# Expert tiles of the first layer: another depth of the pipeline between TensorE, ScalarE and VectorE

## The edit

The pipeline of the stage is one tile deeper. TensorE does, between the hidden products of tile k and those of tile k+1: both expert numbers (k-2 and k+1) one after the other, down product of tile k-2, transposes of the rows of tile k+2, transpose of the hidden part of tile k-1, and then the hidden products of tile k+1. ScalarE copies the rows of tile k+2 before the hidden part of tile k-1; VectorE copies the down product two tiles behind; SyncE issues its loads six tiles ahead of its stores in program order. The number of buffers, the shapes and the arithmetic stay.

```diff
-            with sp.Fori(0, NTILE0 // 2 - 2) as q:
+            for k in range(6):
+                rows0_in(0, k, k < 2)
+            with sp.Fori(0, NTILE0 // 2 - 3) as q:
                 for u in range(2):
-                    rows0_in(q, u + 3)
+                    rows0_in(q, u + 6)
                     rows0_out(q, u)
...
-            def tile0(q, u, first=False, final=False):
-                e = expert0_of(q, u)
-                pe.wait_ge(xst_ready.sem, xst_ready.at(q, u + 1))
-                pe.wait_ge(hk_ready.sem, hk_ready.at(q, u - 1))
+            def hidden0(q, k, e):
+                pe.wait_ge(xst_ready.sem, xst_ready.at(q, k + 1))
+                pe.wait_ge(hk_ready.sem, hk_ready.at(q, k - 1))
                 for h in range(KC):
...
                 last.then_inc(gate_ready.sem, 1)
-                if not first:
-                    turn_hidden0(q, u)
-                if not final:
-                    turn_rows0(q, u + 1)
-                if not first:
-                    down0(q, u)
+            def between(q, k, old=True, older=True, rows=True, new=True):
+                e_down = expert0_of(q, k - 2) if older else None
+                e_next = expert0_of(q, k + 1) if new else None
+                if older:
+                    down0(q, k - 2, e_down)
+                if rows:
+                    turn_rows0(q, k + 2)
+                if old:
+                    turn_hidden0(q, k - 1)
+                if new:
+                    hidden0(q, k + 1, e_next)
...
-            def tile0(q, u, first=False, final=False):
-                act.wait_ge(gate_ready.sem, gate_ready.at(q, u + 1))
+            def tile0(q, k, old=True, rows=True):
+                act.wait_ge(gate_ready.sem, gate_ready.at(q, k + 1))
...
-                if not first:
-                    hidden0_kept(q, u)
-                if not final:
-                    rows0_kept(q, u + 1)
+                if rows:
+                    rows0_kept(q, k + 2)
+                if old:
+                    hidden0_kept(q, k - 1)
...
             with dve.Fori(1, NTILE0 // 2) as q:
                 for u in range(2):
                     hidden0(q, u)
-                    rows0_done(q, u)
-            rows0_done(NTILE0 // 2, 0)
+                    rows0_done(q, u - 2)
+            for k in range(2):
+                rows0_done(NTILE0 // 2 - 1, k)
```

More of the change, by code:

```diff
@@ L645, in _ @@
             sp.wait_ge(scattered, 16 * 2 * NTOK)
-            rows0_in(0, 0, True)
-            rows0_in(0, 1, True)
-            rows0_in(0, 2)
-            with sp.Fori(0, NTILE0 // 2 - 2) as q:
+            for k in range(6):
+                rows0_in(0, k, k < 2)
+            with sp.Fori(0, NTILE0 // 2 - 3) as q:
                 for u in range(2):
-                    rows0_in(q, u + 3)
+                    rows0_in(q, u + 6)
                     rows0_out(q, u)
[L653 to L656, removed]
+            for k in range(6):
+                rows0_out(NTILE0 // 2 - 3, k)
             def load_output(r):
@@ L1139, in turn_rows0, with turn_hidden0, down0 @@
                 last.then_inc(xs_turned.sem, 1)
[L1141 to L1152, removed]
+            def turn_hidden0(q, k):
+                pe.wait_ge(hk_ready.sem, hk_ready.at(q, k + 1))
+                pe.wait_ge(htt_ready.sem, htt_ready.at(q, k))
+                nc.tensor.transpose(PS[:, 6, 0:P], HTK0[k % 2], ident[:, :]).then_inc(hk_turned.sem, 1)
+            def down0(q, k, e):
+                pe.wait_ge(htt_ready.sem, htt_ready.at(q, k + 1))
+                pe.wait_ge(ys_ready.sem, ys_ready.at(q, k))
+                nc.tensor.matmul(PS[:, 7, 0:C], lhsT=HTT0[k % 2], rhs=w2[:, bass.ds(e, 1), :]
                                  .rearrange("p e n -> p (e n)"), start=True, stop=True).then_inc(y_out.sem, 1)
-            def tile0(q, u, first=False, final=False):
-                e = expert0_of(q, u)
-                pe.wait_ge(xst_ready.sem, xst_ready.at(q, u + 1))
-                pe.wait_ge(hk_ready.sem, hk_ready.at(q, u - 1))
+            def hidden0(q, k, e):
+                pe.wait_ge(xst_ready.sem, xst_ready.at(q, k + 1))
+                pe.wait_ge(hk_ready.sem, hk_ready.at(q, k - 1))
                 for h in range(KC):
-                    last = nc.tensor.matmul(PS[:, 2 + u, 0:2 * H0], lhsT=XST0[u][:, h, :],
+                    last = nc.tensor.matmul(PS[:, 2 + k % 2, 0:2 * H0], lhsT=XST0[k % 2][:, h, :],
                                             rhs=w1[:, bass.ds(e, 1), h, :].rearrange("p e n -> p (e n)"),
@@ L1164, in tile0 @@
                 last.then_inc(gate_ready.sem, 1)
-                if not first:
-                    turn_hidden0(q, u)
-                if not final:
-                    turn_rows0(q, u + 1)
-                if not first:
-                    down0(q, u)
+            def between(q, k, old=True, older=True, rows=True, new=True):
[9 more added lines that the diff above has]
+                    hidden0(q, k + 1, e_next)
+            e_first = expert0_of(0, 0)
             turn_rows0(0, 0)
-            tile0(0, 0, first=True)
-            tile0(0, 1)
+            turn_rows0(0, 1)
+            hidden0(0, 0, e_first)
+            between(0, 0, old=False, older=False)
+            between(0, 1, older=False)
             with pe.Fori(1, NTILE0 // 2 - 1) as q:
[L1175 to L1180, removed]
+                between(q, 0)
+                between(q, 1)
+            last0 = NTILE0 // 2 - 1
+            between(last0, 0, rows=False)
+            between(last0, 1, rows=False, new=False)
+            e_last = [expert0_of(last0, k) for k in range(2)]
+            down0(last0, 0, e_last[0])
+            turn_hidden0(last0, 1)
+            down0(last0, 1, e_last[1])
             pe.wait_ge(ys_ready.sem, ys_ready.at(NTILE0 // 2, 0))
@@ L1641, in rows0_kept, with hidden0_kept @@
                     .then_inc(xst_ready.sem, 1)
[L1643 to L1647, removed]
-            def tile0(q, u, first=False, final=False):
-                act.wait_ge(gate_ready.sem, gate_ready.at(q, u + 1))
-                act.wait_ge(hk_ready.sem, hk_ready.at(q, u - 1))
-                act.activation(SGT0[u], PS[:, 2 + u, H0:2 * H0], ACT.Silu).then_inc(gsilu_ready.sem, 1)
-                if not first:
-                    hidden0_kept(q, u)
-                if not final:
-                    rows0_kept(q, u + 1)
+            def hidden0_kept(q, k):
+                act.wait_ge(hk_turned.sem, hk_turned.at(q, k + 1))
+                act.wait_ge(y_out.sem, y_out.at(q, k - 1))
+                act.activation(HTT0[k % 2], PS[:, 6, 0:P], ACT.Copy).then_inc(htt_ready.sem, 1)
+            def tile0(q, k, old=True, rows=True):
+                act.wait_ge(gate_ready.sem, gate_ready.at(q, k + 1))
+                act.wait_ge(hk_ready.sem, hk_ready.at(q, k - 1))
+                act.activation(SGT0[k], PS[:, 2 + k, H0:2 * H0], ACT.Silu).then_inc(gsilu_ready.sem, 1)
+                if rows:
+                    rows0_kept(q, k + 2)
+                if old:
+                    hidden0_kept(q, k - 1)
             rows0_kept(0, 0)
-            tile0(0, 0, first=True)
+            rows0_kept(0, 1)
+            tile0(0, 0, old=False)
             tile0(0, 1)
@@ L1662, in _ @@
                 tile0(q, 1)
-            tile0(NTILE0 // 2 - 1, 0)
-            tile0(NTILE0 // 2 - 1, 1, final=True)
-            hidden0_kept(NTILE0 // 2, 0)
+            for k in range(2):
+                tile0(NTILE0 // 2 - 1, k, rows=False)
+            hidden0_kept(NTILE0 // 2 - 1, 1)
             def deltas(r, c):
@@ L2303, in hidden0, with rows0_done @@
                 dve.tensor_tensor(HTK0[u], SGT0[u], PS[:, 2 + u, 0:H0], ALU.mult).then_inc(hk_ready.sem, 1)
[L2305 to L2308, removed]
+            def rows0_done(q, k):
+                dve.wait_ge(y_out.sem, y_out.at(q, k + 1))
+                dve.wait_ge(ys_stored[k % 2].sem, ys_stored[k % 2].at(q, k // 2))
+                dve.tensor_copy(YS0[k % 2], PS[:, 7, 0:C]).then_inc(ys_ready.sem, 1)
             hidden0(0, 0)
             hidden0(0, 1)
-            rows0_done(0, 1)
             with dve.Fori(1, NTILE0 // 2) as q:
```

## The program it belongs to

```python
B, S, D = (2, 256, 256)
H = 128
E = 16
K = 2
def _gated_mlp_act(y):
    u, g = jnp.split(y, 2, axis=-1)
    return u * jax.nn.silu(g)
...
xf = x.reshape(-1, D)
scores = jax.nn.softmax(xf @ Wg.T, axis=-1)
wk, idx = jax.lax.top_k(scores, K)
cw = jnp.sum(jax.nn.one_hot(idx, E, dtype=xf.dtype) * wk[..., None], axis=1)
h = _gated_mlp_act(jnp.einsum('td,edh->teh', xf, W1))
z = jnp.einsum('te,teh,ehd->td', cw, h, W2)
ys = _gated_mlp_act(xf @ Ws1) @ Ws2
return (z + ys).reshape(x_shape)
```

## Where the time went without the edit

| what | us |
|---|---|
| median of three runs | 3289.6 (3288.32 to 3291.96) |
| the profiled execution's own time | 3289.33 |
| its span | 3287.6 |
| first hidden product of the stage begins | 534.68 |
| last copy of a down product begins | 782.04 |
| TensorE busy in the stretch 540 to 780 us | 168.44 |
| VectorE / ScalarE busy there | 55.86 / 56.75 |
| granted TensorE clock there | 1.00 |

### Its profile

How to read it: one execution, slowest core, us unless ns; L and a number is a source line. 1 busy time by engine, 2 the same in 40 slices (tenths; PEclk the granted TensorE clock), 3 DMA queues, 4 the chain that set the end, 5 groups by cost and what they waited for, 6 DMA issues and landing times. The chain is left out here.

```text
span 3287.6 us, 56013 instructions
## 1 busy us (share of the span) xinstructions
PE 2396.9 (73%) x19162; PEld 1285.0 (39%) x19163; DVE 1500.3 (46%) x3138; ACT 1272.9 (39%) x2407; POOL 326.1 (10%) x348
## 2 busy tenths in 40 slices
PE   2788813664868888778546678778887798999990
PEld 1444402442334444444334322222225454666650
DVE  2766531223467787767722165656662311111123
ACT  0233201221446666666443345545555211333320
POOL 0000043003111100110002300000000420000006
PEclk9898967997989898888777789989996799999995
DMA  8100012222656534565316522112100131111115
GB/s 229 66 0 0 0 54 90 85 85 65 187 108 132 122 89 100 113 134 124 72 40 219 164 76 62 52 52 73 53 30 0 61 118 61 46 45 46 45 42 149
DMA packets 301606, 270.37 MB, mean 82 GB/s; under 512 B 143584, under 2 KB 273776, under 8 KB 299376
## 3 DMA queue, kind: packets, MB, share of 16 engines
q1 hardware_dynamic: 288752, 233.25, 26.5%
q0 software_dynamic: 12672, 34.62, 3.6%
HBM read 145.44 MB, written 122.19 MB: 81 GB/s over the span
## 5 line engine op out<-in xcount | busy, mean ns | idle before, releaser
L2454 DVE TENSOR_REDUCE R<-PS 128x1 f32<-128x512 f32 x512 | 322.8, 685 | 166.8 <-PE PS L1370 157.1
L1859 ACT ACTIVATE R<-PS 128x512 f32<-128x512 f32 x512 | 276.2, 592 | 215.7 <-PE PS L1384 214.0
L1519 PE MATMUL PS<-EXP,R 128*128 x576 | 274.4, 599 | 0.0
L1370 PE MATMUL PS<-EXP 96*128 96x512 bf16 x512 | 191.3, 416 | 85.8 <-DVE R L2454 57.9
L2588 DVE TENSOR_TENSOR R<-R,PS 128x512 f32<-128x512 f32 x72 | 49.5, 688 | 371.8 <-PE PS L1519 371.8
L1682 ACT ACTIVATE EXP<-PS 32x512 f32<-32x512 f32 x256 | 150.3, 587 | 126.6 <-PE PS L1218 124.3
L1673 ACT ACTIVATE EXP<-PS 32x512 f32<-32x512 f32 x256 | 150.0, 586 | 94.1 <-PE PS L1197 86.3
L1384 PE MATMUL PS<-EXP 97*128 97x512 bf16 x512 | 161.8, 403 | 24.3 <-DMA EXP<-R 22.7
L1042 PE MATMUL PS<-EXP,WA 128*128 128x512 f32 x320 | 143.7, 598 | 3.9 <-DVE EXP L2185 3.9
L1393 PE MATMUL PS<-R,EXP 128*32 128x512 f32 x1024 | 143.3, 633 | 2.8 <-ACT R L1859 2.7
L1370 PEld LDWEIGHTS PS<-EXP 96*128 96x128 bf16 x512 | 45.8, 99 | 253.4 <-DVE R L2454 189.9
(11 more groups left out here) (333 smaller groups left out, 4195.7 us busy)
## 6 DMA issues: line engine op xcount, KB each, us to landing
EXP<-stack SPq DMA_DIRECT2D x384, 64.0 KB, 2.2
stack<-EXP SPq DMA_DIRECT2D x64, 192.0 KB, 2.7
xs<-WA SPq DMA_DIRECT2D x5, 2048.0 KB, 16.0
R<-xs SPq DMA_DIRECT2D x80, 128.0 KB, 2.0
ys<-R SPq DMA_DIRECT2D x80, 128.0 KB, 1.7
xs<-WA SPq DMA_DIRECT2D x4, 2304.0 KB, 17.3
WA<-xs SPq DMA_DIRECT2D x72, 128.0 KB, 2.0
ys<-WA SPq DMA_DIRECT2D x72, 128.0 KB, 1.7
```

Of the source, the lines that this page charges most:

```text
L1370: nc.tensor.matmul(PS[:, s % 2, :], lhsT=q[0:SROWS, 0, hh, qt * P:qt * P + P], rhs=q[0:SROWS, 1, hh, :], start=True, stop=True).then_inc(m ...
L1519: last = nc.tensor.matmul(PS[:, bank, :], lhsT=XST[u][:, h, :], rhs=w[:, bass.ds(e, 1), h, :].rearrange("p e n -> p (e n)"), start=h == 0, ...
L1859: act.activation(PT[kt % 2][:, hh, :], PS[:, 3 + hh, :], ACT.Exp, scale=DH ** -0.5)\
L2454: dve.tensor_reduce(MXS[n % 2][:, s:s + 1], PS[:, s % 2, :], AX.X, ALU.max)\
```

## Timing with the edit

New time over old: 0.9905, so faster.

| kernel | median us | runs |
|---|---|---|
| before | 3288.96 (3288.32 to 3291.96) | 4 |
| changed | 3256.77 (3249.26 to 3263.0) | 4 |

The ratio is 0.9905, with a 95% interval of 0.9882 to 0.9928: the kernel became 32.2 us (1.0%) faster. The profiled execution of the changed kernel took 3253.4 us, its span is 3251.7 us.

The account below looks back on a forecast made before the run. TensorE's instruction stream and a chain through ScalarE were taken as the bound. Some 78 tiles times 0.6 us is 47 us, about 2 given back: 3289.6 - 45 = 3244.6 us, predicted as 3244, range 3228 to 3268.

Parts of the forecast that it names:

- the stream and the chain through ScalarE: In the changed stage: TensorE's instruction stream, together with one chain through ScalarE, bounds a tile, 3.09 us each before.
- That the sequencer runs ahead of the array: On TensorE: the down product's expert number is there at 650.3 us, while the hidden products still run.
- the case that the two reads stand in full between the hidden products: Strongest way to a slower kernel: 1.4 us of reads exposed, 3.4 us a tile, 3315 us; slower given 0.05.
- The size of the stand: TensorE's sequencer waits for ScalarE's copy of the turned hidden part before the down product; some 0.6 us a tile goes.
- The work that remains: The sequencer's own work for a tile after the change, both number reads included: about 2.5 us.
- this sum exceeds the array's time: The sequencer's about 2.5 us a tile exceeds products and transposes, about 1.9 us, so TensorE still idles on issue.
- Loads and stores having two tiles of slack: In the changed stage: loads and stores keep two tiles of slack, as before the change.
- Filling and draining: At the ends of the stage: the deeper pipeline's filling and draining give back about 2 us.

## Afterwards

### Why the prediction was right, and where a term was off

Forecast were 3244 us with a range of 3228 to 3268; measured were 3256.77 us against 3288.96 before. The gain was put at 45 us and is 32. The mechanism held; two terms of its sum were off.

**The main cause, shown.** For each tile TensorE's sequencer reads the expert number twice, once for the hidden products and once for the down product. In the kernel before, with the number for the down product already read, it stood in every tile until ScalarE had copied the turned hidden part. The change makes that copy a tile earlier than its use, the stand goes, and a tile takes 2.67 us in place of 3.08. With the read for the down product taken out of the kernel before, the time stayed (ratio 0.9997), and the time from the wait instruction to the next one grew from 0.6 to 1.3 us: the copy ended the tile, and that read lay beside the chain. With the same read taken out of the changed kernel, the kernel took 3196.95 us and the stage 165.6 us in place of 222.2, 0.72 us less for each of 79 tiles (0.74 between two tiles of the timeline), the length of a read: there the instructions are the bound. What bounds a tile has passed from a chain with a wait in it to the sum of the instruction stream. Instructions were a part of the chain before as well: ahead of the hidden products TensorE idled 0.59 us a tile on issue, behind the read of their number. The prediction named both, the stream and the chain through ScalarE; that this other read lay in the chain is read from the rows, and no run took it out.

**That the sequencer runs ahead of the array** was read from the number that was there at 650.3 us while hidden products from 649.35 still ran, and it held: after the change both reads begin at 641.5 us, before the hidden products' first record at 641.56, and the time never came near the 3315 us that were forecast for the case that the two reads stand in full between the hidden products. The Trainium skill (TensorE: Matmul & The Clock Gate, the table at its head) gives TensorE an instruction queue of 64 entries. The trace agrees in so far as the sequencer ran ahead over two hidden products and three transposes; no run here shows the limit.

**The size of the stand** is the larger of the two terms that were off. The prediction took it from the end of the number read (650.4 to 650.5) to the start of the down product (651.1), 0.6 us. But the last steps of that stretch, the wait instruction itself and the register operation of 60 ns at 651.0 with its way to the array, are work that stays when nobody waits: after the change it is still 0.2 us from the end of the read (642.9) to the same register operation (643.1). The stand proper was 0.7 - 0.2 = 0.5 us, 0.47 to a hundredth. That accounts for 0.13 us a tile, 10 us of the 13 missing.

**The work that remains** was put at 2.5 us a tile and is 2.67. From 3.08 less a stand of 0.47 one comes to 2.61, so some 0.06 us a tile, 5 us in all, are work that the new program has more. The sequencer's rows bear it out: in the stretch 560 to 680 us there are 16.5 of them a tile before and 17.3 after, and short ones follow each other by about 0.1 us, so 0.8 of them is an estimated 0.08 us. The forecast that this sum exceeds the array's time held: with one read out, a tile without idle time took 1.79 us.

**Loads and stores having two tiles of slack** was a statement of the prediction. It held for the changed kernel (no idle time of TensorE is put down to a load in the stretch 560 to 740 us) and for the kernel before (with its loads of rows one store earlier it had a ratio of 1.0007), but it hung on SyncE's order more than was said. With the old depth and the old order, only the two reads moved ahead of the down product, about every second tile waited for rows whose load stood behind a store, and the kernel took 3300.03 us. With the loads one store earlier as well, it took 3262.48.

**Depth or place of the reads.** The prediction did not part them. With the new depth and the read for the hidden products back at its old place the kernel took 3252.78 us, ratio 0.9891: at the new depth the place gives nothing. But the depth is not the only way: at the old depth, with the reads together and the loads of rows earlier, the ratio was 0.9942 and the sequencer stood nowhere either. A tile took 2.79 us there, and 0.10 of the 0.12 us above the changed kernel's 2.67 are loads of the number that took up to 0.56 us in place of 0.30; why is open. So what counts is that the sequencer never comes to its wait before the copy has ended, and more than one order does that.

**Filling and draining** were put at 2 us. The stage as a whole became 32.4 us shorter, 79 steps of 0.41 us are 32.4, so they cost next to nothing. The sum closes: 10 us from the stand and 5 from the added work, less these 2, are the 13 missing.

### What to carry to other kernels

Where an engine's instruction stream holds register loads and address work, read the sequencer's rows too, and part the time in which it stands from the time in which it works: only the stand can be taken away by a deeper pipeline. A quick test of which one bounds is to leave out one such read; the one for the down product was worth nothing before this change and 0.74 us a tile after it. The result holds for the read that was left out alone: the other one, ahead of the hidden products, lay in the chain by its rows, and no run left it out. Once the sequencer never stands, the next gain is fewer instructions, not more depth (for instance each expert number read once and kept for the later product, which no run here tried); and a move that pushes a product back also pushes back the store behind it, and every load that stands after that store in the queue's program order.

### What the runs showed of the hardware that was not expected

A read of one number from SBUF into a register of TensorE's sequencer costs 0.75 us in all, of which the load itself is 0.30 us and the rest the register operations and the assertion around it (in the changed kernel the first of two reads begins at 641.5 us, the second ends at 642.9). The loop's branch is another such cost. Its rows in the changed kernel, stretch 560 to 680 us:

```profile
L1179 PEldq COMPARE_BRANCH  x22: 207/208/208, 563.1 to 676.3; - x22
L1179 PEldq FUSED_REGOPS  x22: 68/68/68, 563.3 to 676.6; - x22
```

The branch took 0.21 us each time, and the tile that holds it is 2.82 us long where the other is 2.53. The Trainium skill (Advanced Engine Details and Errata, Control Flow Timing) gives a compare-and-branch about 108 ns; this trace has 208 ns on TensorE, and the measurement decides.

A label of the profile needs care here: in the kernel with the new depth and the reads apart, 0.39 us of idle TensorE is put down to ScalarE's copy of the rows. That copy began at 641.65 us and was of rows two tiles ahead; the sequencer had begun its read at 641.1, came to the assertion that ends it at 641.7, and went on through its waits without standing, a row every 0.1 us, to the hidden products at 642.11. The release that came last is not what one waited for if the waiting engine had not yet come to its wait.
